# Two shared tiles in the plan stage, expert 0 split during attention, early flags, and another order of two code paths

**Profiler page.** The page is one execution under the profiler, slowest core; times in us unless marked ns, Lnnn a source line. Parts: engine busy times, 40 slices in busy tenths (PEclk is TensorE's granted clock), DMA queues, the critical chain, the costliest instruction groups (busy, mean ns, idle before and its releaser), DMA issues.

```text
span 789.3 us, 16047 instructions
## 1 busy us (share of the span) xinstructions
PE 718.3 (91%) x4790; PEld 576.0 (73%) x4791; DVE 465.5 (59%) x1490; ACT 255.9 (32%) x804; POOL 273.2 (35%) x329
## 2 busy tenths in 40 slices
PE   0889999988799999999987899999999989999996
PEld 0558888755668888888865577777777767888884
DVE  6455776753355566666635644445444475777775
ACT  0035566541036555666610212222222230000000
POOL 5132334421212244433215689619000052222221
PEclk9989999988989999999999999999999999999998
DMA  9550111210051011104017256535323313222332
GB/s 342 166 189 16 42 41 41 74 64 31 18 172 32 16 43 42 40 28 148 28 35 263 81 168 205 186 107 172 93 93 94 105 58 104 80 80 92 93 94 66
DMA packets 39494, 75.77 MB, mean 96 GB/s; under 512 B 7633, under 2 KB 13777, under 8 KB 38929
## 3 DMA queue, kind: packets, MB, share of 16 engines
q1 hardware_dynamic: 26688, 40.27, 15.9%
q0 software_dynamic: 7568, 25.43, 9.8%
q10 hardware_dynamic: 5184, 9.44, 3.2%
HBM read 48.65 MB, written 26.48 MB: 95 GB/s over the span
## 4 chain that ended last, share of the span: by engine, by line
PE 79%; DVE 10%; issue 4%; ACT 4%; DMA 2%; SPq 1%; POOL 0%; DVEq 0%; POOLq 0%; ACTq 0%
PE s_ps L907 13%; PE s_ps L943 10%; PE o_ps L839 10%; PE m_ps L777 8%; PE s_ps L770 7%; PE o_ps L960 5%; PE p_ps L829 5%; PE m_ps L927 4%; PE s_ps L801 3%; PE o_ps L927 3%; PE m_ps L705 3%; PE s_ps L860 2%; PE m_ps L813 2%; PE p_ps L705 2%; ACT probs L1005 1%
## 5 line engine op out<-in xcount | busy, mean ns | idle before, releaser
L907 PE MATMUL s_ps<-big_r,q_r 128*128 x432 | 103.5, 395 | 1.1 <-DVE q_r L1378 1.1
L839 PE MATMUL o_ps<-bias_v,p_sb 128*128 128x96 f32 (+2 forms) x768 | 102.5, 278 | 1.8 <-ACT p_sb L1009 1.8
L839 PEld LDWEIGHTS o_ps<-bias_v,p_sb 128*128 128x128 f32 x768 | 95.8, 195 | 8.8 <-issue 3.8
L907 PEld LDWEIGHTS s_ps<-big_r,q_r 128*128 128x128 f32 x432 | 79.8, 188 | 23.1 <-issue 7.0
L1005 ACT ACTIVATE probs<-probs,neg_max 128x128 f32<-128x128 f32 (+1 forms) x192 | 81.4, 429 | 44.5 <-DVE neg_max L1211 44.5
L1009 ACT COPY p_sb<-p_ps 128x512 f32<-128x512 f32 x96 | 54.5, 583 | 113.6 <-PE p_ps L829 113.4
L943 PE MATMUL s_ps<-big_r,q_r 128*128 128x512 f32 x336 | 81.8, 400 | 2.6 <-DVE big_r L1307 1.9
L943 PEld LDWEIGHTS s_ps<-big_r,q_r 128*128 128x128 f32 x336 | 63.2, 191 | 16.6 <-DVE big_r L1307 2.7
L636 POOL DMA_INDIRECT expert_in<-h_sb,slot_u x32 | 33.9, 1061 | 114.0 <-DVE slot_u L1263 108.3
L777 PE MATMUL m_ps<-big,o_t 128*128 128x512 f32 x128 | 64.5, 642 | 2.8 <-ACT o_t L996 2.8
L770 PE MATMUL s_ps<-x_t,big 128*128 128x128 f32 x512 | 62.4, 278 | 2.0 <-ACT x_t L993 2.0
(11 more groups left out here) (214 smaller groups left out, 1328.9 us busy)
## 6 DMA issues: line engine op xcount, KB each, us to landing
expert_out<-probs ACTq DMA_DIRECT2D x36, 256.0 KB, 2.0
big<-in_L_ffn_routed_w_dram SPq DMA_DIRECT2D x12, 512.0 KB, 7.7
big<-in_L_ffn_routed_w_dram POOLq DMA_DIRECT2D x12, 512.0 KB, 5.6
x_sb<-expert_in SPq DMA_DIRECT2D x19, 256.0 KB, 2.6
xn<-expert_in SPq DMA_DIRECT2D x19, 256.0 KB, 2.8
x_sb<-in_x_dram SPq DMA_DIRECT2D x17, 256.0 KB, 2.6
big<-in_mask_BxSxS_bk_dram SPq DMA_DIRECT2D x4, 1024.0 KB, 9.4
out_dram<-acc SPq DMA_DIRECT2D x16, 256.0 KB, 2.0
```

Of the source, the lines that this page charges most:

```text
L839: ins = nc.tensor.matmul(o_ps[:, h * DH:h * DH + cols], p_sb[n % 2][:, k * P:(k + 1) * P], vals[width][:, tile_k * D + h * DH:tile_k * D + ...
L907: ins = nc.tensor.matmul(bank[k], row_part[k][i][:, c * P:(c + 1) * P], big_r[:, ds(at[k] + (ring_at[j] + c * 2 * F), 2 * F)], start=c == ...
```

**Starting point.**

| what | value |
|---|---|
| time, median of 3 | 788.32 us |
| profiled execution, its own time | 791.05 us |
| its span | 789.3 us |
| mean granted TensorE clock | 0.973 |
| TensorE matmul busy | 718.3 us (91%) |
| VectorE busy | 465.5 us (59%) |
| ScalarE busy | 255.9 us (32%) |
| GpSimd busy | 273.2 us (35%) |

**Reference program.**

```python
x = x + _L0_xattn_ref(_layernorm(x), ctx_1024, ctx_1024, mask_BxSxS2_bk1, Wq, bq, Wk, bk, Wv, bv, Wo, bo, 16)
...
logits = xf @ router_w + router_b
topk_vals, topk_idx = jax.lax.top_k(logits, BEST_K)
gates = jax.nn.softmax(sparse, axis=-1)
routed = jax.vmap(_expert, in_axes=(None, 0, 0, 0))(xf, routed_w1, routed_w3, routed_w2)
routed_out = jnp.einsum('etd,te->td', routed, gates)
shared_out = jax.vmap(_expert, in_axes=(None, 0, 0, 0))(xf, shared_w1, shared_w3, shared_w2).sum(axis=0)
# _expert: silu(xf @ w1) * (xf @ w3) @ w2
```

**Change tried.** The plan stage runs shared tiles 0 and 1 whole, with a second set of PSUM banks and a second gated tile, and turns and splits tile 2 before the loop; tile 0 is normed for it by a new step `again` inside the last attention stage. Expert 0's weights are split by ScalarE and GpSimd in a new step `e_split` at the entry of batch 1, with a semaphore for each of the two early weight loads. The shared weights are split by GpSimd behind the experts, into the places of experts 4 and 5. Part of the plan (the slots) is worked out after `plan_ok`. Both flags that choose ONE or TWO are loaded before batch 0, and batch 0 has TWO as the first branch and ONE as the Else; batch 1 keeps ONE first.

```diff
--- before.py
+++ after.py
@@ -47,7 +47,7 @@
 WT_AT = 2 * WIDE_KV
-PROBS_AT = RING * WEXP
+PROBS_AT = EARLY * WEXP
 BASE = 1
@@ -137,8 +137,8 @@
...
 ENTRY = """after x_turn, after clock 5, old h_turn, after q_proj 0, after q_proj 1, after q_proj 2, after q_proj 3,
-           after q_cast 0, after q_cast 1, after mask, after kv 0, old router, after kv 1, old rank, after clock 6"""
-OLD_ALONE = "old h_turn, old clock 3, old router, old clock 5, old rank, old clock 14, old rows_end"
+           after q_cast 0, after q_cast 1, after mask, early e_split, after kv 0, old router, after kv 1, old rank, after clock 6"""
+OLD_ALONE = "old h_turn, old clock 3, old again, old router, old clock 5, old rank, old rows_end"
 def steps(order, tiles):
@@ -310,7 +313,12 @@
...
         k_part = [big_r[:, KEYS_AT + i * KEYS:KEYS_AT + (i + 1) * KEYS].rearrange("p (c k) -> p c k", c=DC) for i in range(2)]
-        part_w = [big_r[:, i * SHARED * WEXP:(i + 1) * SHARED * WEXP] for i in range(2)]
+        part_w = [big_r[:, at:at + SHARED * WEXP] for at in (0, RING * WEXP)]
+        probs_r = nc.alloc_sbuf_tensor_at("probs_r", [P, 4 * D], F32R, offset=probs_at)
+        p_sb_r = nc.alloc_sbuf_tensor_at("p_sb_r", [P, D], F32R, offset=p_sb1_at)
+        h_first = [probs_r[:, 3 * D:4 * D], p_sb_r[:]]
+        g_second = p_sb[0]
         h_part, g_part = ([q_r[:, (i + k) * D:(i + k + 1) * D] for k in range(2)] for i in (0, 2))
...
@@ -395,13 +406,13 @@
...
             with engine.If(narrow == 1):
+                ones_k = [engine.value_load(win_tab[0:1, B + b:B + b + 1], min_val=0, max_val=1) for b in range(B)]
                 for b in range(B):
-                    one = engine.value_load(win_tab[0:1, B + b:B + b + 1], min_val=0, max_val=1)
                     def batch(width, b=b):
...
                         order = STEPS[width]
-                        tile(width, entry_order(width), {"old": f - 1, "after": f} if b else {"after": f}, first=True, b=b)
+                        tile(width, entry_order(width), {"old": f - 1, "after": f, "early": f} if b else {"after": f}, first=True, b=b)
                         tile(width, order, {"next": f, "after": f + 1, "start": f}, first=True, b=b)
...
@@ -409,17 +420,17 @@
...
                         tile(width, order, {"old": f + (TB - 2), "new": f + (TB - 1), "last": f + (TB - 1)})
-                    with engine.If(one == 1):
-                        batch(ONE)
+                    with engine.If(ones_k[b] == b):
+                        batch((TWO, ONE)[b])
                     with engine.Else():
-                        batch(TWO)
+                        batch((ONE, TWO)[b])
                 tile(ONE, OLD_ALONE, {"old": NT - 1})
...
                         tile(WIDE, STEPS[WIDE], {"new": b * TB + i})
-                tile(WIDE, "new rows_end", {"new": NT - 1})
+                tile(WIDE, "new e_split, new again, new rows_end", {"new": NT - 1})
         @block.sync
...
@@ -626,6 +638,12 @@
...
                         mask_bias(width, bias_v[:] if width is WIDE else mask_b[:, 0:width.keys], mask_ok)
+                    if step == "e_split":
+                        whole, of_part, pieces = expert_parts(0)
+                        pool.wait_ge(e0_big, 1)
+                        for w in pieces:
+                            ins = nc.gpsimd.tensor_tensor(of_part[SMALL][:, w], whole[:, w], of_part[BIG][:, w].bitcast(F32), ALU.subtract)
+                        ins.then_inc(e0_parts, 1)
                     if step == "o_add":
...
@@ -669,9 +687,8 @@
             pool.wait_ge(o_proj_ps, NT)
-            pool.wait_ge(early_in, 16 * 3 * EARLY)
+            pool.wait_ge(early_in[1], 16 * 3)
             pool.wait_ge(mid_in, 16 * 3 * (RING - EARLY))
-            pool.wait_ge(e0_parts, 1)
             for e in range(1, E):
...
@@ -680,6 +697,18 @@
...
                 expert_split(nc.gpsimd, e, e_big, e).then_inc(e_parts, 1)
+            for n in range(SHARED):
+                at = PAIRS_AT + 1 + RING + n
+                units = pool.value_load(unit_tab[0:1, at:at + 1], min_val=1, max_val=UNITS_MAX)
+                wait_apart(pool, r_down, BASE + units, pool_waited)
+                pieces = [slice(o, o + PIECE) for o in range(n * WEXP, (n + 1) * WEXP, PIECE)]
+                for w in pieces:
+                    ins = nc.gpsimd.tensor_copy(part_w[BIG][:, w], shared_w[:, w])
+                ins.then_inc(w_big, 1)
+                pool.wait_ge(w_big, n + 1)
+                for w in pieces:
+                    ins = nc.gpsimd.tensor_tensor(part_w[SMALL][:, w], shared_w[:, w], part_w[BIG][:, w].bitcast(F32), ALU.subtract)
+                ins.then_inc(w_parts, 1)
             for k in range(2):
...
@@ -848,26 +877,29 @@
...
                 pe.wait_ge(hs_ok, t + 1)
-                turn(m_ps, h_f).then_inc(hs_turned, 1)
-            def shared(t):
+                turn(p_ps[1] if isinstance(t, int) and t == SHARED else m_ps, h_f).then_inc(hs_turned, 1)
+            up_bank = [bank[0:2], [p_ps[0][:], p_ps[1][:]]]
+            gated_whole = [g_t, g_second]
+            down_bank = [m_ps, o_ps]
+            def up_whole(t):
                 pe.wait_ge(hs_t_ok, t + 1)
...
                         for c in range(DC):
-                            ins = nc.tensor.matmul(bank[n][:, f * P:(f + 1) * P], up[:, c, f * P:(f + 1) * P],
+                            ins = nc.tensor.matmul(up_bank[t][n][:, f * P:(f + 1) * P], up[:, c, f * P:(f + 1) * P],
                                                    h_t[:, c * P:(c + 1) * P], start=c == 0, stop=c == DC - 1)
                     ins.then_inc(up_ps, 1)
-                h_turn(t + 1)
-                pe.wait_ge(down_ok, BASE + t)
+            def down_whole(t):
                 for e in range(SHARED):
...
                     for f in range(FC):
-                        ins = nc.tensor.matmul(o_ps[:], g_t[:, (e * FC + f) * P:(e * FC + f + 1) * P],
+                        ins = nc.tensor.matmul(down_bank[1 - t][:], gated_whole[t][:, (e * FC + f) * P:(e * FC + f + 1) * P],
                                                weights(shared_w, e)[1][:, f], start=e + f == 0,
...
@@ -875,15 +907,15 @@
...
             h_turn(0)
-            shared(0)
-            keep_clock(12)
-            pe.wait_ge(hs_t_ok, 2)
-            pe.wait_ge(down_ok, BASE + 1)
+            keep_clock(3)
+            up_whole(0)
+            h_turn(1)
+            up_whole(1)
+            down_whole(0)
             pe.wait_ge(plan_ok, 1)
             pairs = pe.value_load(unit_tab[0:1, PAIRS_AT:PAIRS_AT + 1], min_val=PAIRS_MIN, max_val=PAIRS_MAX)
-            down_bank = [m_ps, o_ps]
             def rows_turn(p, k):
...
@@ -895,6 +927,9 @@
...
                 rows_turn(0, k)
+            down_whole(1)
+            h_turn(2)
+            pe.wait_ge(down_ok, BASE + 2)
             pe.wait_ge(e0_parts, 1)
...
@@ -931,16 +966,13 @@
                 wait_apart(pe, e_parts, next_expert, pe_waited)
-            wait_apart(pe, r_y, BASE + 2 * pairs, pe_waited)
-            shared(1)
-            def up_parts(t):
+            def up_parts(t, parts=h_part):
                 pe.wait_ge(h_parts, t - 1)
...
                         for i, j in PRODUCTS:
-                            ins = nc.tensor.matmul(bank[n], h_part[i][:, c * P:(c + 1) * P], up[j][:, c, :],
+                            ins = nc.tensor.matmul(bank[n], parts[i][:, c * P:(c + 1) * P], up[j][:, c, :],
                                                    start=c == 0 and (i, j) == PRODUCTS[0], stop=c == DC - 1 and (i, j) == PRODUCTS[-1])
...
@@ -964,7 +996,8 @@
             pe.wait_ge(w_parts, SHARED)
-            up_parts(2)
+            up_parts(2, h_first)
+            wait_apart(pe, r_y, BASE + 2 * pairs, pe_waited)
             h_turn(3)
...
@@ -988,6 +1021,12 @@
...
                 for step, n, when, t in steps(order, tiles):
+                    if step == "e_split":
+                        whole, of_part, pieces = expert_parts(0)
+                        act.wait_ge(early_in[0], 16 * 3)
+                        for w in pieces:
+                            ins = nc.scalar.copy(of_part[BIG][:, w], whole[:, w])
+                        ins.then_inc(e0_big, 1)
                     if step == "x_turn":
...
@@ -1013,19 +1052,20 @@
...
                 nc.scalar.copy(h_t[:], m_ps[:]).then_inc(hs_t_ok, 1)
-            def shared(t, copies=True):
-                for n in range(SHARED):
+            def up_tanhs(t, g, banks, halves):
+                for n in halves:
                     act.wait_ge(up_ps, SHARED * t + n + 1)
-                    nc.scalar.activation(g_t[:, n * F:(n + 1) * F], bank[n][:, 0:F], ACT.Tanh, scale=0.5).then_inc(th_ok, 1)
-                if copies:
-                    h_copy(t + 1)
+                    nc.scalar.activation(g[:, n * F:(n + 1) * F], banks[n][:, 0:F], ACT.Tanh, scale=0.5).then_inc(th_ok, 1)
             h_copy(0)
             act.wait_ge(spare_zero, 16)
```

(92 more changed lines are left out.)

**Estimate beforehand.** The prediction took TensorE, busy 91% of the span, to bound the kernel. Its terms summed as 788.3 + 5.5 - 13 - 4.5 + 2.5 = 778.8 us; it said 778.5, range 770 to 786, faster 0.93.

**Outcome.** Faster: a run takes 0.7% less time than it did.

The change took 784.44 us, the median of 10 runs (780.80 to 787.28), against 788.62 us for the kernel before on the same chips (787.02 to 794.18). The ratio is 0.993, 95% interval 0.9905 to 0.9954: faster by less than 1%. That ratio is worth about 5.5 us; the two medians lie 4.2 us apart. The profiled execution took 783.53 us with a span of 781.8 us, 7.5 us less than the span before.

What follows compares the result with a forecast made beforehand.

Steps and rivals of the forecast that it cites:

- what the prediction named first and second: Second shared tile put into TensorE's plan-stage idle time, 5.5 us more; shared-weight split moved to GpSimd, 14 us less behind the loop.
- The plan stage, 5.5 us more forecast: Last rank to expert loop: with the second shared tile put in, the loop starts near 451.7 instead of 446.2.
- the 2 us for leaving the branch: Plan stage, right behind the last rank: 2 us counted for TensorE to leave the branch.
- The other terms of this sum: Plan stage: turn and copy 1.5 us, up projections 8.9 + 7.4, turn between 0.9, downs 3.7 each, row turns 1.3, rest 1.5 to 4.
- Behind the loop, 14 us less and 1 given back: Behind the expert loop: f32r tiles start at once, 14 us less; 1 us given back for gathers coming a little late.
- its last fifth: Expert loop: GpSimd stands idle for the loop's last fifth and makes the shared-weight split during the loop.
- Batch switch, 4.5 us less forecast: Between batches: one jump and the late flag load go, ending VectorE's issue gaps and TensorE's wait and low clock; 4.5 us less.
- Start, 2.5 us more forecast: Start of the kernel: a jump and a load are added, 2.5 us more.
- The strongest case for slower: Plan stage grows 12 us, start 4 us, GpSimd's 22 us of splits bring shared weights late: about 791 us; slower 0.04.

**Why the prediction of 778.5 us and a faster kernel came out as it did.**

The direction was right, and the 784.44 us lie in the range of 770 to 786 us, near its slow end. That the sum came out within 6 us is in part luck: the start was 4.7 us worse than its term and the batch switch 3.3 us better, and 3.1 us came in the body of batch 0, for which there was no term. The main cause is what the prediction named first and second: TensorE's second shared tile went into time in which TensorE stood idle in the plan stage, and behind the expert loop nothing was left to wait for, since GpSimd had split the shared weights. With the new plan stage alone, flags and branches as before, the kernel took 783.85 us beside 790.86 us; with flags and branch order alone it took 791.28 us. By the traces the plan stage grew by 7.6 us and the loop by 1.7, and the 14.2 us behind the loop went. From TensorE's last routing step (the last rank) to the end this made 364.7 us out of 369.4, so about 5 us won; with the new plan stage alone it was 363.7 us, with flags and branch order alone 369.5.

**The plan stage, 5.5 us more forecast: 7.6 measured, and 1.7 in the loop.** The step that failed was the 2 us for leaving the branch. TensorE's first turn (its transpose of tile 0) came 5.2 us behind the last rank, 5.6 before, and 5.0 to 5.7 in all six experiments. Before, 14 clock matmuls (fill-in work that keeps TensorE busy), 3.18 us in all, lay in that gap. Put back, they did not add their length: the turn came 5.5 us behind the rank, and the profile shows no releaser for the idle time in front of it. That TensorE's next instructions were still missing there is my reading; no run shows it directly. Without them the granted clock of the plan stage was 0.90 instead of 1.00 (0.94 in the kernel before, which had them too), and the loop's first product took 7.36 us instead of 5.72. I had read the clock matmuls as time that the change could use, and they were the cheap filling of a gap that stays. With them back the stretch up to the end of that product was 38.8 us instead of 41.3. The three other traces without them took 40.8 to 42.2 us. The other terms of this sum came out about 1 us under in all: the first up projection took 7.5 us for 8.9, the turn and copy in front of it 2.2 for 1.5. The load of the rows did not set the pace, as it had before: TensorE came to them 8.1 us behind its issue, against 5.4 before, without a wait.

**Behind the loop, 14 us less and 1 given back: 14.1 less, nothing given back.** The gathers did not come late. GpSimd had stood idle for 84.85 us in front of them in the kernel before, over 40% of the loop and not its last fifth, and still had 63.00 us after the change. Their first issue took 4.22 us before, beside VectorE's 3.36 us subtract of two SBUF tiles, and 1.05 us after, without it:

```profile
639.45 4.22 POOL L693 DMA_INDIRECT x_sb<-expert_out,slot_g  x1 [0.89 <-POOL slot_g L690]
```

```profile
646.23 1.05 POOL L722 DMA_INDIRECT x_sb<-expert_out,slot_g  x1 [0.89 <-POOL slot_g L719]
```

With the split back behind the loop it took 4.22 us again, TensorE stood still for 11.05 us, and the kernel took 798.08 us, 9 us over the kernel before beside it. The Trainium skill, GPSIMD Engine Reference, section Specifications, says that GpSimd's SBUF interfaces are shared with VectorE and contend with its instructions that have two SBUF inputs; the three traces agree.

**The split of expert 0 was no term of the sum, and most of the gain needs it.** Put back on VectorE in the plan stage, behind the second tile's gates, it made rank to loop 38.6 us instead of 34.0, and the kernel took 790.57 us, the time of before. In the traces 4.0 us of this lie behind the last rank, nearly all of the 4.8 us won there; 3.3 us lie in the body of batch 0 and are not shown to come from the split. In the kernel before it cost nothing: it ended at 442.7 us, and TensorE turned the first rows only at 444.0. With the second tile's gates in front of it, it ended at 452.5 us.

**Batch switch, 4.5 us less forecast: 7.8 measured.** The mechanism was right, the term too small. VectorE's gap fell from 10.7 to 5.0 us, TensorE's wait for it went, and the 32 matmuls that had run at the low clock in 6.6 us took 3.8. With early flags and the old order the stretch was 27.9 us, with both 25.0, with neither 32.8: 5.0 us belong to the flags, 2.8 to the order.

**Start, 2.5 us more forecast: 7.2 measured.** This term was mis-sized most. With both flags loaded early and the old order TensorE's first turn came 2.95 us behind the writing of the flags, with flags and order as before 2.1 to 2.6 us; the new order, in which batch 0 jumps to the Else, moved it to 6.8 us, and a second gap of 1.9 us followed two matmuls into the first projection, which the kernel with the old order doesn't have; together the order cost 6.2 us. The Trainium skill, Runtime: NRT & Kernel Launch, section Instruction fetch mechanics, says that a taken branch to code outside the part already loaded has to fetch it before it can go on. The trace agrees in so far as the gaps have no releaser and grew by 3.9 and 1.9 us when only the order of the two bodies changed; no run here shows the fetch itself. So the order lost those 6.2 us to win 2.8 at the switch: with the order alone put back the kernel took 780.68 us, the fastest of all (4 runs, ratio 0.9844 to the kernel before beside it, interval 0.9791 to 0.9897).

**The strongest case for slower** had asked for 12 us in the plan stage, 4 at the start and late weights. The start came out worse than that; the shared weights were never waited for.

**The body of batch 0** had no term. It took 148.9 us instead of 152.0, at a granted clock of 0.97 against 0.93, and 149.4 to 150.3 in four of the six experiments, 152.2 in the other two: flags and order alone, and expert 0's split put back. The difference lies in the clock of its last matmuls. The last two output projections took 12.9 us in the kernel before, 12.0 in these two and 8.7 in the change, at unchanged code. What set the clock there stayed open, so these 3.1 us of the shorter span are not shown to be the change's doing.

**What to carry to other kernels.**

Before work is moved into a gap, ask what the engine itself can start there: here the 5.0 to 5.7 us gap behind the branch stayed whatever stood behind it in program order, and 14 clock matmuls in front of it were free (5.5 to 5.6 us with them, 5.0 to 5.7 without). The granted clock of the plan stage was 0.94 to 1.00 in the three kernels that had them and 0.87 to 0.91 in the five that hadn't. When a tile of work is moved, list what it used to hide and what has slack only because of it: here the tile paid with two weight splits moved along, and with either of them put back at the place tried the kernel was no faster than before (ratios 1.000 and 1.0105). The order of two branch bodies is worth measuring by itself: one jump cost TensorE 3.9 us at the start, more than the order won later.

**What the runs showed of the hardware that I had not expected.**

GpSimd's work slows VectorE as well as the other way round. While GpSimd ran its 7.6 us of subtracts at the batch switch after the change, VectorE's small instructions of 0.17 us took up to 1.08 us, and its subtract of 128x512 took 1.64 us instead of the 0.69 us before:

```profile
213.70 7.59 POOL L645 TENSOR_TENSOR big_r<-big,big_r 128x512 fp32r<-128x512 f32 x6
...
216.38 1.08 DVE L1289 TENSOR_TENSOR picked<-one_hot 128x8 bf16<-128x8 f32 x1
...
220.20 1.64 DVE L1194 TENSOR_TENSOR big_r<-q_buf,big_r 128x512 fp32r<-128x512 f32 x1
```

For the same two instructions the kernel with flags and order alone, whose GpSimd was idle then, has 0.17 and 0.69 us:

```profile
218.87 0.17 DVE L1252 TENSOR_TENSOR picked<-one_hot 128x8 bf16<-128x8 f32 x1
...
222.32 0.69 DVE L1157 TENSOR_TENSOR big_r<-q_buf,big_r 128x512 fp32r<-128x512 f32 x1
```

A cast with one input, of the same 128x512 tile, took 1.25 us instead of 0.43, while some small instructions at the start of GpSimd's subtracts kept their 0.17 us. It did no harm there: the stretch was 25.0 us with GpSimd's split in it and 24.9 us in the kernel with flags and order alone, which has none.
